# A one-hot compare whose two operands become 16-bit integers held in FP16

### Which function is being tuned?

```python
edge_index = jnp.stack([src, dst])
edge_index_t = jnp.stack([src, dst], axis=1)
h = jnp.maximum(_layernorm(x, axis=-1), 0.0)
x = x + gnn0(h, edge_index, edge_weight, W0, b0, W1, b1, W2, b2)
h = jnp.maximum(_layernorm(x, axis=-1), 0.0)
x = x + gnn1(h, edge_index_t, kernel, kernel_attention)
h = jnp.maximum(_layernorm(x, axis=-1), 0.0)
x = x + gnn2(h, edge_weight1, edge_index, Wq, Wk, We, Wv, Wo, bo, g1, b1, F1, bf1, F2, bf2, g2, b2)
h = jnp.maximum(_layernorm(x, axis=-1), 0.0)
x = x + gnn3(h, src, dst, edge_weight, edge_weight_n2, decay_lam)
# gnn0 (three times) and gnn3 (once) end in
#   segment_sum(norm[:, None] * h[row], col)
# which is a product with a dense matrix A[src, dst] of summed edge weights
```

### What does the change do?

The low bits `LO` are stored as FP16 in place of FP32 (their values are whole numbers from 0 to 127), and an FP16 copy `iota128` of the first 128 numbers is made once. The low-bit compare of the build and of the loop reads both; its output was BF16 already and stays so. In the loop the iota operand of this compare so moves from PSUM to SBUF. In the build's odd blocks the last tile of `LW` is now the last tile of `LB` times the weight, with a wait for the compare that makes `LB`, where it was a compare and a multiply on the FP32 iota.

```diff
-        LO = sb("blk_src_lo", [P, TB, NBK])
+
+        LO = sb("blk_src_lo", [P, TB, NBK], FP16)
+        iota128 = sb("iota128", [P, P], FP16)
...
                     V.tensor_copy(ident16[:], ident[:]).then_inc(wx, 1)
+                    V.tensor_copy(iota128[:], iota400[:, 0:P]).then_inc(wx, 1)
...
-                            V.tensor_tensor(LB[:, k, :, :], iota400[:, None, 0:P].to_broadcast(shape),
+                            V.tensor_tensor(LB[:, k, :, :], iota128[:, None, :].to_broadcast(shape),
                                             LO[:, :, j:j + 1].to_broadcast(shape), ALU.is_equal).then_inc(s_lb, 1)
                             if j % 2:

-                                V.tensor_scalar(LW[:, k, TB - 1, :], iota400[:, 0:P], LO[:, TB - 1, j:j + 1], weights[:, TB - 1, j:j + 1],
-                                                ALU.is_equal, ALU.mult)
+                                dve.wait_ge(s_lb, j + 1)
+                                V.tensor_scalar(LW[:, k, TB - 1, :], LB[:, k, TB - 1, :], weights[:, TB - 1, j:j + 1], None, ALU.mult)
...
-                            V.tensor_tensor(BLB[:, j % SL, :, :], IOTA[:, None, 0:P].to_broadcast(shape),
+                            V.tensor_tensor(BLB[:, j % SL, :, :], iota128[:, None, :].to_broadcast(shape),
                                             LO[:, :, j:j + 1].to_broadcast(shape), ALU.is_equal).then_inc(b_lb, 1)
```

### Where does the old version spend its time?

How to read it: one execution, slowest core, us unless ns; L and a number is a source line. 1 busy time by engine, 2 the same in 40 slices (tenths; PEclk the granted TensorE clock), 3 DMA queues, 4 the chain that set the end, 5 groups by cost and what they waited for, 6 DMA issues and landing times. The chain is left out here.

```text
span 2807.2 us, 39241 instructions
## 1 busy us (share of the span) xinstructions
PE 2414.4 (86%) x13968; PEld 1997.5 (71%) x13968; DVE 1629.5 (58%) x3601; ACT 1224.5 (44%) x2932; POOL 768.8 (27%) x848
## 2 busy tenths in 40 slices
PE   6999998999999888778887888887888878887799
PEld 5999998445454688667777777776777777776444
DVE  5999998000000399756666666666666666664300
ACT  4999998000000388434333444333344433343400
POOL 2000000000000000045555555555555555551000
PEclk7999999999999899877788777778777777777799
DMA  4456556878778275143343343334334333432386
GB/s 102 116 151 169 149 145 161 300 249 303 264 286 285 54 131 114 28 138 107 104 136 107 104 129 108 106 113 124 106 104 129 108 105 112 127 102 63 113 282 199
DMA packets 450138, 409.29 MB, mean 146 GB/s; under 512 B 198650, under 2 KB 346980, under 8 KB 449930
## 3 DMA queue, kind: packets, MB, share of 16 engines
q1 hardware_dynamic: 406116, 298.75, 35.6%
q0 software_dynamic: 38656, 106.27, 13.0%
q10 hardware_dynamic: 5158, 1.61, 0.3%
HBM read 275.48 MB, written 110.58 MB: 138 GB/s over the span
## 5 line engine op out<-in xcount | busy, mean ns | idle before, releaser
L1630 POOL DMA_INDIRECT l_kv_rows<-rows_kv,src_i x784 | 741.1, 945 | 614.9 <-PE psum L1783 355.4
L1815 PE MATMUL psum<-w_onehot,w_lo_weighted 128*128 128x225 f32 (+4 forms) x1960 | 474.6, 405 | 13.5 <-issue 13.4
L1815 PEld LDWEIGHTS psum<-w_onehot,w_lo_weighted 128*128 128x128 f32 x1960 | 439.7, 257 | 49.9 <-issue 23.3
L1806 PE MATMUL psum<-l_onehot,l_exp_scores_messages 128*128 128x64 f32 x1568 | 264.1, 295 | 214.7 <-issue 213.1
L1806 PEld LDWEIGHTS psum<-l_onehot,l_exp_scores_messages 128*128 128x128 f32 x1568 | 237.0, 216 | 223.7 <-issue 222.8
L1668 ACT COPY w_columns<-psum 128x400 f32<-128x400 f32 x196 | 94.5, 482 | 611.5 <-remote 594.8
L1083 PE MATMUL psum<-l_dense_in,l_h_rows 128*128 128x512 f32 (+1 forms) x870 | 349.5, 548 | 0.0
L741 PE MATMUL psum<-w_onehot,w_lo_weighted 128*128 128x225 f32 (+4 forms) x1960 | 340.1, 320 | 4.5 <-DVE w_onehot L714 4.5
L1714 DVE TENSOR_SCALAR w_onehot<-psum,blk_key 128x225 f32<-128x225 f32 (+4 forms) x980 | 337.3, 385 | 0.0
L741 PEld LDWEIGHTS psum<-w_onehot,w_lo_weighted 128*128 128x128 f32 x1960 | 319.9, 191 | 7.9 <-DVE w_onehot L714 4.6
L1658 ACT ACTIVATE w_lo_weighted<-w_lo,blk_w 128x128 f32<-128x128 bf16 x980 | 307.7, 393 | 0.0
(11 more groups left out here) (281 smaller groups left out, 2972.9 us busy)
## 6 DMA issues: line engine op xcount, KB each, us to landing
l_dense_in<-dense_w SPq DMA_DIRECT2D x105, 1280.0 KB, 6.0
dense_w<-w_columns SPq DMA_DIRECT2D x25, 1600.0 KB
dense_w<-w_columns SPq DMA_DIRECT2D x12, 3200.0 KB, 12.9
counts<-w_count_columns SPq DMA_DIRECT2D x25, 800.0 KB
l_dense_in_early<-dense_w SPq DMA_DIRECT2D x15, 1280.0 KB, 7.5
l_kv_rows<-rows_kv,src_i POOLq DMA_INDIRECT x784
l_q_window<-rows_q SPq DMA_DIRECT2D x196, 32.0 KB
rows_kv<-w_columns SPq DMA_DIRECT2D x5, 640.0 KB
```

Source lines behind the costliest of these rows:

```text
L1630: pool.indirect_dma_start(out=KV[:, k, t, :], out_offset=None, in_=t_kv, in_offset=bass.IndirectOffsetOnAxis(ap=srcI[:, g, t:t + 1], axis= ...
L1806: last = nc.tensor.matmul(s[:, W:2 * W], EX[:, g % 2, t, :], OH[:, g % 3, t, :], start=(t == 0), stop=(t == TILES - 1))
L1815: last = nc.tensor.matmul(B_PS[j % 2][:, a:a + n], BLW[:, j % SL, t, :], BOH[:, j % SL, o:o + n], start=(t == 0), stop=(t == TB - 1), skip ...
```

### How fast was the old version?

| | |
|---|---|
| median of 3 runs | 2804.12 us |
| profiled execution: its time, its span | 2808.97 us, 2807.2 us |
| PE / DVE / ACT / POOL busy, of the span | 86% / 58% / 44% / 27% |
| granted TensorE clock, mean | 0.864 |
| build, 110 to 560 us: PE, DVE, ACT busy | 429.27, 373.27, 366.31 us of 450 |
| loop, 1500 to 2700 us: PE, DVE, ACT, POOL busy | 967.36, 739.16, 470.86, 575.41 us of 1200 |
| low-bit compare in the build, line 707 | 196 times, 787 / 816 / 1142 ns (min, median, max) |
| low-bit compare in the loop, line 1708 | 196 times, 809 / 815 / 826 ns |
| VectorE's own last tile, line 711 | 98 times, median 340 ns |

### Faster or slower?

Faster: a run takes 2.4% less time than it did.

The changed kernel takes 2737.33 us (median of 9 runs, 2723.12 to 2744.37), the kernel before 2803.22 us (10 runs, 2801.0 to 2810.35). The ratio is 0.9758, 95% interval 0.9742 to 0.9775: faster by 2.4%. The profiled execution took 2724.41 us with a span of 2722.7 us, 84.5 us less than the 2807.2 us of before.

A forecast was written before the change was run, and what follows sets the result against it. It took TensorE to bound the build, and TensorE's issue gaps with GpSimd's wait for transposes to make the loop's round. The terms summed to about 0 us: 2804 us, between 2793 and 2813 us, 0.61 for within 0.2%.

The forecast's parts named there:

- The compare would stay near 815 ns: Low-bit compare, build and loop: 16-bit operands leave it near 815 ns, as two-source 16-bit ops ran at the plain rate.
- The build would not gain: Build: TensorE is busy 429 of 450 us and hardly waits, so VectorE does not bound it; gain about 0 us.
- The sixth: Build: the share of its time that VectorE was said to keep free.
- a halved compare: Build: at about 410 ns it would free 58 us of VectorE, but gain at most ScalarE's wait, about 8 us.
- The last tile of odd blocks: Build, 339 ns: one scalar less but a wait for the compare; even within 100 ns, off TensorE's path.
- In the loop VectorE has idle time: Loop: VectorE idles 180.9 us in 1000 us before its second compare; a shorter compare only adds idle time, gaining almost nothing.
- the move of the iota out of PSUM is free: Loop compare: 816 ns with iota in SBUF, 818 ns in PSUM, so the move alone should cost nothing.
- The strongest way to the other side: Loop: two SBUF operands hold GpSimd's gathers; 0.4 us per round, 40 us over 98, 2844 us; slower by over 0.2%: 0.17.

### Why the prediction missed

The prediction was 2804 us, no change, from 2793 to 2813 us; it came out 2737.33 us, ratio 0.9758.

**The compare would stay near 815 ns although its operands get 16 bits.** Right: 817 ns in the build (816 before) and 815 ns in the loop (815 before).

**The build would not gain, as VectorE does not bound it and keeps about a sixth of its time free.** The forecast held, by luck, and its reason did not. The sixth came from a window of 110 to 560 us, of which 89 us lie behind the build; up to 471 us VectorE was busy 359.67 of 361 us, TensorE 356.56 and ScalarE 353.29. That a halved compare would gain the build at most 8 us was worked out as if VectorE had room. No run shows what it would have gained, for no compare got shorter; TensorE, nearly full as well, would have been next. What VectorE did lose shows: in the profiled executions the build ended 5.2 us later, and the change without its loop operand in SBUF took 1.0025 times the kernel before, about 7 us of 2862 us. The last tile of odd blocks was taken as even. It got shorter (340 to 286 ns), but now waits for the compare in front of it and starts 851 ns behind the compare's start in place of 735 ns; from the compare to the one-hot behind it the 98 odd blocks lost 6.2 us. That VectorE's stream is longer by this is measured; a build without the wait was not run.

**In the loop VectorE has idle time, so what it does there cannot shorten the round, and the move of the iota out of PSUM is free.** This is the step that failed. It took idle time for freedom from consequence, and priced the move by the compare's own time alone (818 ns with the iota in PSUM, 816 ns with it in SBUF). The main cause of the outcome is that the loop's compare, with both operands now in SBUF, holds up a gather of GpSimd that starts while it runs: 1.60 us in place of 0.95 us, about 0.66 us later for all gathers behind it. TensorE's issue gaps (idle time between single matmuls that no wait in the profile explains), which come with a series of gathers, then begin later, and the four transposes that GpSimd waits for at the end of a round are done before them. A round with the transposes ahead of the gaps takes 12.64 us after the change, one with them behind the gaps took 13.66 us before it; 84 of 93 rounds are of the short kind after the change, 14 before. The kernel before agrees with this: its 7 short-kind rounds without a pause of GpSimd take 12.55 us. The proof is a kernel that has nothing of the change, but a GpSimd memset of 0.65 us ahead of the 4th gather of each round: 0.9532 times the kernel before. The same memset behind the 8th gather gave 1.0001, ahead of the 8th 0.9993. The move of the one operand alone, in FP32, gave 0.9672, and the whole change without that move 1.0025.

**The strongest way to the other side: the held gather would add 0.4 us to each of 98 rounds, 2844 us.** The mechanism was right and its size near: 8 gathers of 1009 in place of 945 ns are 0.51 us more in the mean round. The sign was wrong. The gathers were taken as the chain that sets the round, so that what delays them delays all. In the 79 rounds of the kernel before with late transposes GpSimd then stood idle 3.88 us in the median until they came; a delay of 0.66 us inside the series was paid for out of that wait, which is 2.22 us in the median of the changed kernel's 84 rounds with the transposes ahead of the gaps. The waits of the kernel before already had GpSimd 268.4 us behind the transposes in 1000 us of the loop, and TensorE 162.7 us in issue gaps. What was not asked is what the order of the two within a round is, and what would turn it round.

The Trainium skill (SBUF — State Buffer, Who interferes with whom) says that a VectorE instruction with two SBUF inputs contends with a GpSimd instruction that reads SBUF. The trace agrees: a gather that starts 0.02 us behind such a compare takes 1.60 us, and one that starts 0.20 us ahead of the next compare keeps its 0.95 us.

**TensorE's clock rose as well, and it is not what makes the short rounds short.** The granted clock in the middle of the loop rose from 0.78 to 0.88 of 2.4 GHz, a mix of its two levels, and the block matmul's mean fell from 405 to 376 ns. No run held the clock and moved the gaps, but the rounds of the traces part the two. Call a round early when its transposes come ahead of the gaps and late when behind, and leave out those in which GpSimd pauses by itself. Then the changed kernel's early rounds take 12.55 us both where the round's granted clock is below 0.80 (14 rounds) and where it is above 0.92 (21 rounds). In the kernel before 5 early rounds at 0.77 take 12.49 us, where 68 late rounds below 0.80 take 13.73 us. Late rounds do depend on it: 11 of them above 0.80 take 13.25 us. Their transposes, directly behind the gaps, took 1.06 us for four in the round shown, and 0.60 us ahead of the gaps in the changed kernel. With half of the gathers left out there were nearly no gaps, and the clock was 0.98.

### What carries over to other kernels?

Before an edit is called harmless because its engine has idle time, look at the timeline of one round and ask which instruction of another engine starts while the edited one runs, and whether they share a way into SBUF. Where two engines wait for each other once per round, find the order of the stall and of the work that the other waits for: a delay of half a microsecond put ahead of the stall can be worth 5%, and the same delay behind it nothing. When a change gains although its own instruction got no faster, add the suspected delay to the kernel before by itself; that tells the delay from everything else the edit did. And take the busy share of a stage from its own first to last instruction: a window that reached 89 us too far made an engine that was full look a sixth free.

### What did the runs show of the hardware?

A gather of GpSimd that starts while a VectorE compare with two SBUF operands runs is held up. Started 0.02 us behind such a compare of 0.81 us it took 1.60 us, about 0.3 us behind it 1.35 us (30 gathers, median); 62 gathers that started 0.2 us ahead of the compare took 0.95 us. With one operand in PSUM none was: 109 gathers started while such a compare of the kernel before ran, and the longest took 0.96 us.

TensorE's issue gaps come with GpSimd's indirect gathers. With 8 gathers per round (128 rows of 1 KB each) its matmuls come one at a time from about 8.0 us after the first gather starts, in the late rounds of the kernel before, and signals that others wait for come late: in the round shown of the changed kernel the transposes end at 1809.03 us, and ScalarE, waiting for them, starts at 1811.82 us. In the round shown of the kernel before TensorE's block is done at 1809.38 us, and ScalarE starts to copy it at 1815.80 us. With 4 gathers per round the loop's messages matmuls wait 40 us on issue in all, where one of their two lines alone waited 213 us (213.1 us of issue ahead of line 1806 in the page before). The mechanism stays open.

The loop has two rhythms. The kernel before had 14 of 93 rounds in the short one, half of them in the rounds where GpSimd pauses by itself; the changed kernel had 9 of 93 in the long one. Where that pause of 1.86 us, every 12th round, comes from stays open too.
